# TensorE's loop over the 22 middle iterations written out as straight code

### What is the reference?

```python
def layer(h, p):
    q, k, v = h @ wq + bq_, h @ wk + bk_, h @ wv + bv_        # split into 16 heads
    scores = jnp.einsum('bhqd,bhkd->bhqk', q, k) * scale
    scores = scores * smask                                   # smask: (i & j) == 0
    a = jax.nn.softmax(scores, axis=-1)
    att = jnp.einsum('bhqk,bhkd->bhqd', a, v) @ wo + bo_
    h = _ln(h + att, g1, be1)
    ff = jax.nn.gelu(h @ w1 + b1_, approximate=False) @ w2 + b2_
    return _ln(h + ff, g2, be2), None
h, _ = jax.lax.scan(layer, h, params)
x = x + ga * _ln(h, lnf_g, lnf_b)
x = x + gb * _L0_ffn_ref(_layernorm(x) * (1 + cb) + sb, ...)   # 16 experts, top 4, and a shared one
```

### What does the change do?

TensorE's program for iterations 1 to 22 is written out 22 times, with constants for the values of its waits. The programs of the other engines, and TensorE's later loop over the sequences in the expert part, stay as they are.

```diff
             project(0, "q", ring[:, 0, :])
             project(0, "v", ring[:, 1, :])
             iteration(0, with_tail=False)
-            with pe.Fori(1, ITERS - 1) as it:
+            for it in range(1, ITERS - 1):
                 iteration(it)
             iteration(ITERS - 1, with_next=False)
             spread(ITERS - 1)
```

### What did one profiled run look like?

One profiled execution on the slowest core, in us unless ns is written; L12 is line 12 of the kernel. 1 busy time (PEld: TensorE's weight loads), 2 busy tenths in 40 slices (PEclk: granted clock), 3 DMA queues, 4 the chain that ended last, 5 costly groups with the idle time before them and its releaser, 6 DMA issues.

```text
span 3628.4 us, 161866 instructions
## 1 busy us (share of the span) xinstructions
PE 3057.8 (84%) x67516; PEld 2011.5 (55%) x67516; DVE 2606.6 (72%) x9159; ACT 1679.1 (46%) x1969; POOL 1335.2 (37%) x2047
## 2 busy tenths in 40 slices
PE   4798888889889888888888888888988988975699
PEld 1656655655555565565565665565565566553233
DVE  3877777786786787786787777778678778754544
ACT  3445454454454464554454545445445445435222
POOL 3424434533533532542542443353353354230000
PEclk8899999998999999999899999999889999987899
DMA  2101101110100100110110110110010010020000
GB/s 78 27 18 39 29 18 38 37 30 18 39 28 19 40 27 19 38 30 17 38 29 17 39 35 13 36 38 29 18 39 28 19 40 29 18 77 12 3 9 12
DMA packets 91118, 105.93 MB, mean 29 GB/s; under 512 B 64880, under 2 KB 68208, under 8 KB 90400
## 3 DMA queue, kind: packets, MB, share of 16 engines
q1 hardware_dynamic: 86944, 82.95, 8.2%
q10 hardware_dynamic: 3456, 12.58, 0.9%
HBM read 53.53 MB, written 29.36 MB: 23 GB/s over the span
## 4 chain that ended last, share of the span: by engine, by line
PE 63%; DVE 16%; issue 11%; ACT 9%; DMA 1%; SPq 0%; DVEq 0%; ACTq 0%
PE acc L648 23%; PE ring L606 15%; PE acc L557 5%; DVE red L1026 5%; PE ring L574 4%; ACT score L847 3%; PE acc L563 3%; DVE score L1075 2%; PE acc L738 2%; PE ring L727 2%; PE ring L728 2%; DVE q_t L1026 1%; PE red L668 1%; DVE res L928 1%; PE ring L622 1%
## 5 line engine op out<-in xcount | busy, mean ns | idle before, releaser
L648 PE MATMUL acc<-score,diag 32*32 32x128 f32 (+6 forms) x37440 | 939.4, 254 | 199.3 <-issue 167.9
L648 PEld LDWEIGHTS acc<-score,diag 32*32 32x32 f32 x37440 | 817.0, 137 | 348.3 <-issue 313.6
L606 PE MATMUL ring<-k_t,diag 32*32 32x64 f32 (+5 forms) x26688 | 900.1, 288 | 117.4 <-ACT score L847 63.6
L1026 DVE TENSOR_TENSOR red<-red,score 128x32 f32<-128x32 f32 (+5 forms) x2520 | 759.8, 301 | 265.1 <-ACT score L847 204.1
L1264 POOL TENSOR_TENSOR q_t<-q_t,score 128x64 f32<-128x64 f32 (+4 forms) x1728 | 860.5, 498 | 135.5 <-POOL q_t L1264 0.2
L606 PEld LDWEIGHTS ring<-k_t,diag 32*32 32x32 f32 x26688 | 630.1, 136 | 452.3 <-issue 391.5
L847 ACT ACTIVATE score<-ring 128x1024 f32<-128x1024 f32 (+3 forms) x456 | 419.7, 937 | 564.3 <-PE ring L606 564.3
L1075 DVE TENSOR_TENSOR score<-red,score 128x64 f32<-128x64 f32 (+6 forms) x3312 | 655.0, 273 | 0.8
L865 ACT ACTIVATE score<-score 128x1024 f32<-128x1024 f32 (+3 forms) x456 | 420.1, 967 | 93.2 <-DVE score L1075 92.6
L1239 POOL TENSOR_TENSOR n_t<-n_t 128x512 f32<-128x512 f32 x240 | 293.9, 1224 | 455.9 <-DMA v_scratch<-n_t 438.9
L1093 DVE TENSOR_TENSOR red<-red,score 128x64 f32<-128x64 f32 (+5 forms) x1536 | 387.3, 252 | 57.0 <-ACT score L865 1.8
(11 more groups left out here) (186 smaller groups left out, 2674.8 us busy)
## 6 DMA issues: line engine op xcount, KB each, us to landing
wb_s<-in_wb SPq DMA_DIRECT2D x24, 581.0 KB, 5.6
h_in<-h_scratch SPq DMA_DIRECT2D x24, 512.0 KB, 5.5
diag<-gl SPq DMA_DIRECT2D x768, 16.0 KB
v_scratch<-n_t SPq DMA_DIRECT2D x24, 512.0 KB, 4.4
diag<-v_scratch SPq DMA_DIRECT2D x768, 16.0 KB
h_scratch<-att ACTq DMA_DIRECT2D x24, 512.0 KB, 6.2
wa_s<-in_wa SPq DMA_DIRECT2D x24, 193.5 KB, 5.8
score<-in_x_t SPq DMA_DIRECT2D x8, 512.0 KB, 6.1
```

Of the source, the lines that this page charges most:

```text
L606: last = mm(view_block(dst[p, c:c + n], rs), diag[p, KEYS_AT[jh], p, jr], view_queries(k_t[p, :], rs), start=True, stop=True)
L648: last = mm(view_queries(acc[p, :], rs), diag[p, VALS_AT[jh], p, jr], view_block(score[p, col + off:col + off + n], rs), start=(j == 0), s ...
L1026: V.tensor_tensor(r, r, s, ALU.max).then_inc(s_max, 1)
```

### How long did it take before?

| | |
|---|---|
| measured, median of 3 runs | 3648.43 us (3639.99 to 3657.06) |
| profiled execution | 3630.26 us |
| its span | 3628.4 us |
| TensorE busy | 3057.8 us (84%), 67516 matmuls and as many weight loads |
| VectorE, ScalarE, GpSimd busy | 2606.6 (72%), 1679.1 (46%), 1335.2 us (37%) |
| mean granted clock of TensorE, share of full | 0.919 |
| chain that ended last | PE 63%, DVE 16%, issue 11%, ACT 9%, DMA 1% |
| instruction transfers, the larger queue | 551 packets, 9.03 MB |

### Did it help?

The edit saved 2.9% of the run time.

| | before | after |
|---|---|---|
| measured, median | 3648.6 us (3639.99 to 3657.06) | 3543.35 us (3536.07 to 3549.76) |
| ratio to before | | 0.9711, 95% interval 0.968 to 0.9742 |
| profiled execution | 3630.26 us | 3539.64 us |
| mean granted clock, share of full | 0.919 | 0.938 |
| mean of the 21 boundaries: L668's end to L756 | 24.16 us | 20.40 us |

The kernel takes 105 us less (by the interval 94 to 117 us); 85 us were forecast. The last four lines of the table are read from the two timelines, boundary by boundary, from the one between iterations 1 and 2 to the one between 21 and 22, which are those where the loop jumped back.

A forecast was written before the change was run, and what follows sets the result against it. Bound by a chain from TensorE through VectorE and ScalarE and back. 76 us for 21 jumps at 3.6 us plus 9 us for register work: 3648 - 85 = 3563 us, range 3525 to 3602.

The forecast's parts named there:

- The boundary from iteration 0: Iteration 0 into 1, TensorE: no gap, L756 19.08 us after L668, against 23.72 us in the loop; 4.64 us per jump.
- VectorE's own jump: L1111's end to L1023: 2.15 us gap taken for VectorE's jump, leaving 2.49 to 4.64 us per jump; 3.6 taken, 76 us.
- register work ahead of the waits: Ahead of TensorE's waits in the loop: constants replace register work, saving 9 us, an estimate without a row.
- The strongest way to the other side: TensorE's straight code: two more 3.34 us stalls per iteration, 147 us against 76, about 3719 us; held unlikely, slower 0.04.

### Why was the prediction right?

The kernel became faster by 105 us (3648.6 to 3543.35 us, ratio 0.968 to 0.9742); 3563 us had been forecast, a gain of 85 us, with a range of 3525 to 3602 us.

**The main cause is the jump at the end of TensorE's loop body: it went back over a whole iteration, and it stood on the chain of work that sets the end. Each one cost 3.76 us, 79 us in all.** The chain goes from the denominators (TensorE's last products of an iteration) over their spread, which follows 16 products of the next iteration, to the norm of the iteration that ends; the time from the denominators' end to that norm is called the boundary here. It fell from 24.16 to 20.40 us on average over the 21 boundaries at which the loop had jumped back. That is 79 us of the 86 us by which the 21 iterations became shorter in the profiled executions.

The 3.76 us are two losses of about the same size. The first is a standstill: before, TensorE did nothing for 2.16 us on average behind the jump (1.83 to 2.44 us); after, the products follow without a gap. The second is the clock, which fell to its lower level (0.50 of full) at each of these boundaries and at one of 21 after, so that the 16 products took 3.48 us in place of 2.01 us and the spread 1.44 us in place of 1.10 us, together 1.81 us. The standstill's share is what is left, 1.95 us, because without it TensorE has to wait a little for VectorE ahead of the spread (0.23 us in the timeline of the kernel after). The prediction did not name the clock; its price, read off a whole boundary, held it all the same.

That it is the jump, and which kind, the runs show:

- With two iterations in the body, half of the boundaries have the jump and 24.37 us, the others 20.59 us, in one execution; the clock was low behind each of the 10 jumps, and at 2 of the 11 others.
- With the loop kept and only cut where TensorE waits for VectorE anyway, the kernel took 0.9753 of the time before: what counts is where the jump stands.
- With a jump of a few instructions at each boundary of the straight code, the boundary stayed at 20.40 us, and no more program was brought in (529 packets, as after the change): what cost the time was not a jump as such but the one back over a whole iteration.

That TensorE waits for the program behind the jump to arrive fits the trace, but no run shows it by itself. The kernel before brings in 551 packets of program, the kernel after 529, about one packet more for each of 21 jumps. At all 21 boundaries of the kernel before, a packet starts 0.3 to 0.9 us ahead of the denominators' end, and TensorE goes on 2.7 to 3.2 us after that start. The transfer itself is over within the first 0.7 us of the standstill; what fills the rest is not shown. In the kernel after, the last packet ahead of the denominators' end starts anywhere from 0.0 to 4.0 us before it, and TensorE does not wait.

Point by point:

- *The boundary from iteration 0, straight code before and after, was taken as the sample of what the change would bring, 4.64 us for each jump at most.* Right in the main. It stayed at 19.08 us, and without TensorE's jump the other boundaries fell to 20.40 us. The one boundary it was compared with (23.72 us) was a little better than the mean of 24.16 us, so the whole difference was 5.08 us.
- *VectorE's own jump was to take back part of it, which left 3.6 us for each jump, 76 us.* Right in mechanism: 3.76 us, 79 us. That the number is so near is in part luck, for 3.6 us was taken between two bounds, 2.49 and 4.64 us, and not worked out. VectorE's gap between its last attention step and its first copy of the next iteration stayed at 1.98 us. With VectorE's loop written out too, it fell to 0.10 us, the boundary to 19.14 us and the time to 0.9638 of before. The profile had named a copy by ScalarE as what VectorE waited for there.
- *Another 9 us were added for register work ahead of the waits.* This term had no row and none of the runs supports it; it brought the sum nearer to the result by luck: the kernel that keeps the loop and its register work, but hides the jump, has a period of 127.97 us, against 128.23 us in straight code.
- *The strongest way to the other side was a slower supply of program in straight code, by two more stalls of 3.34 us in each iteration.* It did not come. The stalls in mid-product stayed (those of over 1 us in the product by the values are 85 of together 153.1 us before, 80 of 151.6 us after), and the stretch that holds them took 58.22 us on average, 58.40 us before.
- *The rest.* 85 us were forecast and 105 us measured. The profiled executions give 21 x 4.08 = 86 us for the iterations, of a difference of 90.6 us in their spans. 8.9 us more lie ahead of the first boundary (193.65 against 184.74 us), which the kernel that kept the loop and got a hint ahead of its jump reached at 183.77 us, so they are not the change's; 4.0 us were lost again behind the last of these iterations. The profiled execution of before, 3630.26 us, was below its other ones (3639.99 to 3657.06 us). The last 15 us between profiles and medians were not traced to a cause. Two more kernels without the long jump, one with loops of one pass and one with the short jump, were 112 and 97 us faster than the kernel before measured beside them, so the gain itself is known no better than that.

### What carries over to other kernels?

Where an engine's loop jumps back over a long body (here 5568 matmuls and weight loads), look in its timeline for idle time "issue" behind the last instruction of the body, and compare with a boundary that is straight code already: the difference, times the jumps taken, is the price, less what the loops of other engines hold back. Compare whole boundaries and not the idle time alone: here the clock, fallen to 0.50, nearly doubled the loss (1.81 us beside 1.95 us of standstill). Writing the loop out brought the time to 0.9711 here; turning it so that the jump falls into a wait that is there anyway did nearly as well (0.9753) and kept the loop. The named releaser of an engine's first instruction behind a jump can be wrong, as VectorE's was: the profile blamed ScalarE's copy for a gap of 1.98 us that went to 0.10 us when VectorE's loop was written out.

### What had not been expected

- About half of what a jump cost was TensorE's clock. At the 21 boundaries it stood at its lower level for 4.71 us on average before and for 0.16 us after.
- A hint put ahead of the loop's jump did not shorten the boundary (24.58 us, 24.16 us before) and made the kernel 0.37% slower (1.0018 to 1.0055).
- The loop of two iterations in its body brought only 31 us, although its boundaries alternate as forecast, because the product and its shifts took 59.34 us in place of 58.22 us; its granted clock was 0.924, the kernel after had 0.938. No run here tells which of the two comes from the other.
- Straight code can have a slow boundary too: at one of the 21 boundaries of the kernel after, the spread began 3.26 us behind the denominators in place of 2.10 us. TensorE did not stand still there; its granted clock was 0.55.
- Straight code has not ended the stalls in mid-product, 151.6 us in all, more than the change brought. Of the 80, 55 end 2.1 to 2.9 us after a packet of program starts, where moments taken at random would give 11. This points to the supply of program there too, but no run tests it.
